# Reloads of token tiles issued behind the first transpose of probabilities, second pass of a flash attention kernel

## The chip, the cores and the metric

The kernel runs on the 8 cores of one Trainium2 chip. Every core runs the same program on its own 2048 of 16384 queries. The metric is the device time of one launch, that of the slowest core, in microseconds (us). Three runs of the kernel before took 2349.12, 2354.36 and 2360.74 us, median 2354.36 us.

## The reference

```python
x = x + _layernorm(attn(_layernorm(x)))   # one head of width 1024, 16384 tokens
x = x + _layernorm(ffn(_layernorm(x)))    # 1024 -> 4096 -> 1024

def attn(x, Wq, bq, Wk, bk, Wv, bv):
    q, k, v = x @ Wq.T + bq, x @ Wk.T + bk, x @ Wv.T + bv
    p = softmax(q @ k.T / sqrt(1024))
    return p @ v
def bitlinear(x, W, b):                   # both layers of ffn, gelu between them
    w = mean(abs(W)); Wq = clip(round(W / w), -1, 1) * w
    s = max(abs(x), axis=-1); xq = clip(round(x * 127 / s), -128, 127) * s / 127
    return xq @ Wq.T + b
```

## The kernel before

The products with Wq and Wk are merged into one matrix ahead of the loop (`m16`), so scores are products of prepared queries (`qs`) with normalised tokens, and the probabilities are multiplied with the same normalised tokens (`vr`), the projection by Wv coming last. A core thus holds one kind of tile of the sequence, a normalised token tile of 128 tokens x 1024 in float16.

**Slots.** The attention loop has 128 slots `s`, on every engine. In one slot 256 queries (halves a = 0 and 1) meet 1024 tokens. Eight token tiles make a group, four slots in a row (`s // 4` is the group) use it with four sets of queries. Slots 0 to 63 are the first pass over the sequence (1024 queries), slots 64 to 127 the second (the other 1024). The token tiles are counted in pairs, `kap` = 0 to 119. In the first pass a pair is loaded as float32, normalised by ScalarE into `vr`, transposed into the key buffer `kb` and stored in memory (`xn_scr`). In the second pass (`kap` >= 64) it is reloaded from `xn_scr` by `load_v`, two DMAs of 256 KB each. `vr` is a ring of 10 pairs; a reload writes over pair `kap - 10`. `ahead(s, 5)` is the pair reloaded in slot s, `s - 3` in slots 67 to 122, 56 pairs in all.

**TensorE** (PE) works through a slot in a written order: 28 matmuls of scores in seven strips of four (L577; seven and not eight by a Strassen-like scheme), and between them 32 matmuls of probabilities times tokens (`values`, L592), in four blocks of eight. Blocks (s-1, 0), (s-1, 1) and (s-1, 2) are done in slot s and (s-1, 3) in slot s+1. Blocks 0 and 1 need the first half's transposed probabilities (`pt[:, 0]`), blocks 2 and 3 the second half's (`pt[:, 1]`).

**VectorE and ScalarE** take maxima and combine strips; ScalarE takes the exponentials into `pbuf`, the first half late in its slot, the second half early in the next one (`a_exp`).

**SyncE** (SP) issues most DMAs, one after another: an instruction that waits holds up all behind it. In slot s its order is
1. `turn_p(s-1, 1)`, the second transpose of probabilities of the slot before (L1651 is its wait for the exponentials, L1654 the DMA);
2. if `ahead(s, 4)` is a multiple of 4: the two DMA transposes of that pair into `kb` (`turn`, L1600), behind a wait for its reload;
3. the reload `load_v(ahead(s, 5))` (waits L1612 and L1615, DMAs L1617);
4. the store of a quantised piece of the weights, `w8_scr` (L1696), in the slots that have one;
5. `turn_p(s, 0)`, the slot's first transpose of probabilities;
6. if `ahead(s, 5)` is not a multiple of 4: a wait for its reload (L1726) and its two transposes into `kb` (L1600).

**GpSimd** (POOL) does for each transposed pair four sums of keys (`sums`, L424 to L434), and behind them, in the same slot, issues loads of 1 MB of the feed-forward weights into `wstream` (`stream`, L448). In slots 60 to 77 these serve the sums of their absolute values on ScalarE (`absolute`, L1412), in slots 81 to 117 their quantisation on VectorE (L951, L957); 30 of these second loads are issued behind the sums of a slot.

`sums` of slot s works on pair `ahead(s, 4)`, which the slot before, or for multiples of 4 the same slot, has transposed.

Of the kernel before, what the change touches and what calls it, by code (L numbers as in the profile page):

```python
# [29 lines left out]
NKX = 64  # L30
# [42 lines left out]
def ahead(s, d):  # L73

    k = s + d
    if k < NKX:
        return k
    return k - 8 if 72 <= k < NK + 8 else -1
# [13 lines left out]
def token_tile(kap, b):  # L92

    return (kap // 4 % 16) * 8 + kap % 4 + 4 * b


def last_slot(kg):

    return 4 * (kg if kg < 14 else kg + 2) + 3


def pv_done(kap):

    return 4 * last_slot(kap // 4) + 4


def build_program():
# [23 lines left out]
    with ExitStack() as ctx:  # L131
# [252 lines left out]
        def vt(kap, b):  # L384
            return vr[:, ((kap + 8) % VR) * 2 + b, :]
# [9 lines left out]
        with nc.Block() as block:  # L395
# [1183 lines left out]
            def _(eng):  # L1579
# [10 lines left out]
                def load_x(kap):  # L1590
                    for b in range(2):
                        t = token_tile(kap, b)
                        eng.dma_start(out=xs(kap, b),
                                      in_=x_in[t * P:(t + 1) * P, :]).then_inc(x_here(kap)[0], 16)

                def turn(kap):

                    g = kap // 4
                    for b in range(2):
                        eng.dma_start_transpose(kb[g % 2][:, :, kcols(kap, b)],  # L1600
                                                vt(kap, b)).then_inc(s_k[kap % 8], 16)

                def store_x(kap):

                    for b in range(2):
                        eng.dma_start(out=xn_scr[token_tile(kap, b)],
                                      in_=vt(kap, b)).then_inc(s_xst[kap % 2], 16)

                def load_v(kap):

                    q = kap % 2
                    eng.wait_ge(p_pv, pv_done(kap - VR))  # L1612
                    if kap - VR < NST:
                        eng.wait_ge(s_xst[q], 32 * ((kap - VR) // 2 + 1))
                    eng.wait_ge(s_xst[q], 32 * ((kap - NKX) // 2 + 1))  # L1615
                    for b in range(2):
                        eng.dma_start(out=vt(kap, b),  # L1617
                                      in_=xn_scr[token_tile(kap, b)]).then_inc(s_v[q], 16)

                def store_zn(p, h):  # L1620
                    for a in range(2):
                        t = h * 8 + 2 * p + a
                        if h:
                            eng.wait_ge(d_zn, 2 * p + a + 1)
                        else:
                            eng.wait_ge(g_zn, 2 * p + a + 1)
                        eng.dma_start(out=zn_scr[t], in_=zn[:, a, :]).then_inc(s_zn, 16)
# [21 lines left out]
                def turn_p(s, a):  # L1649

                    eng.wait_ge(a_exp, 4 * s + 2 * a + 2)  # L1651
                    if s >= 2:
                        eng.wait_ge(p_pv, 4 * (s - 2) + 2 * a + 2)
                    eng.dma_start_transpose(pt[:, a, s % 2], pbuf[:, a, :]).then_inc(s_p[a], 16)  # L1654

                def load_z(t):

                    if t >= 2:
                        if t == 2:
                            eng.wait_ge(p_j0, 2)  # L1660
                        else:
                            eng.wait_ge(p_j, t - 2)
                    if t >= 8:
                        eng.wait_ge(s_zn, 16 * (t + 1) if t % 2 else 16 * (t + 2))
                    eng.dma_start_transpose(zt[:, t % 2], zn_scr[t]).then_inc(s_zt[t % 2], 16)

                def load_x2(t):

                    if t < 4:
                        eng.wait_ge(d_zn, 2 * (t // 2) + 2)  # L1670
                    else:
                        eng.wait_ge(d_y, t - 3)
                    eng.dma_start(out=x2(t),
                                  in_=x_in[t * P:(t + 1) * P, :]).then_inc(s_xr[t % 4], 16)

                for s in range(NS):
                    if s:
                        turn_p(s - 1, 1)
                    if 61 <= s < 65:
                        eng.wait_ge(p_m4, s)  # L1680
                        eng.dma_start(out=qs[:, s - 61, 0:4].rearrange("p a b q -> p (a b q)"),
                                      in_=q2_scr[:, s - 61, :]).then_inc(s_q2ld, 16)

                    kap = ahead(s, 4)
                    if 8 <= kap and kap % 4 == 0:
                        if kap >= NKX:
                            eng.wait_ge(s_v[kap % 2], 32 * ((kap - NKX) // 2 + 1))
                        eng.wait_ge(p_m4, last_slot(kap // 4 - 2) + 1)
                        turn(kap)
                    kap = ahead(s, 5)  # L1690
                    if kap >= NKX:
                        load_v(kap)
                    if s - 1 in QUANT:
                        i = QUANT[s - 1]
                        eng.wait_ge(d_wo, i + 1)
                        eng.dma_start(out=w8_scr[i], in_=wo[:, i % 2, :]).then_inc(s_wo[i % 2], 16)  # L1696
                    if s == 124:
                        eng.wait_ge(s_wo[0], 256)
                        eng.wait_ge(s_wo[1], 256)
                        eng.wait_ge(p_m4, 124)  # L1700
                    if s == 125:
                        eng.wait_ge(p_pv, 4 * 124)
                        eng.wait_ge(s_zn, 16 * 8)
                        load_z(0)
                        load_z(1)
                    if s >= 124:
                        for i in range(4 * (s - 124), 4 * (s - 124) + 4):
                            ec, half = divmod(i, 2)
                            dst = (w1a[:, ec] if ec < 7 else w1b)[:, half * 2048:half * 2048 + 2048]
                            eng.dma_start(out=dst, in_=w8_scr[i]).then_inc(s_w1, 16)  # L1710
                    if 64 <= s < 68:
                        store_zn(s - 64, 0)
                    if s == 127:
                        store_zn(0, 1)
                        load_x2(0)
                        load_x2(1)
                    if 8 <= kap < NKX:
                        eng.wait_ge(a_norm, 2 * kap + 2)
                        if kap + 2 < NKX:
                            load_x(kap + 2)  # L1720
                        if kap < NST:
                            store_x(kap)
                    turn_p(s, 0)
                    if 8 <= kap and kap % 4:
                        if kap >= NKX:
                            eng.wait_ge(s_v[kap % 2], 32 * ((kap - NKX) // 2 + 1))  # L1726
                        turn(kap)
# [74 lines left out]
```

## Time and profile before

| | |
|---|---|
| median of 3 runs | 2354.36 us |
| profiled execution, whole | 2364.58 us |
| its slowest core's span (core 0) | 2363.0 us |
| spans of the 8 cores | 2340.8 to 2363.0 us |
| mean granted TensorE clock, cores | 0.988 to 0.992 |
| PE busy | 96% |
| VectorE busy | 68% |
| ScalarE busy | 49% |
| POOL busy | 30% |
| DMA queue of SP and ACT, share of the 16 engines | 63.9% |
| DMA queue of POOL, share of the 16 engines | 10.4% |

The profile is one execution, read on core 0. Times of the rows count from that core's first instruction. Busy time is the time in which an engine had an instruction running; a wait is put down to what released it. The median of the runs is 10.2 us under the profiled execution.

### The profile page before, as it was taken

What the parts mean: (1) busy time and instruction counts of PE and PEld (TensorE: products, weight loads), DVE (VectorE), ACT (ScalarE), POOL (GpSimd) and SP (SyncE); (2) the same over time, 40 slices, a digit from 0 to 9 for tenths busy, and PEclk for the clock granted to TensorE, in tenths of its full rate; (3) what the DMA queues carried; (4) which work ended last, traced back from release to release, by engine and by line L of the source; (5) the groups of instructions that cost most, each with busy time, mean ns of one, the idle gap of its engine ahead of it and who ended that gap; (6) DMA issues with size and microseconds to landing.
All of it is one profiled execution on the core that took longest, in us unless ns stands there. A gap on an engine that the chain in (4) does not pass through costs nothing.

```text
span 2363.0 us, 39008 instructions; the slowest of 8 cores (2340.8 to 2363.0 us)
## 1 busy us (share of the span) xinstructions
PE 2274.5 (96%) x10468; PEld 1021.1 (43%) x10468; DVE 1610.9 (68%) x3582; ACT 1154.5 (49%) x2174; POOL 701.0 (30%) x694
## 2 busy tenths in 40 slices
PE   6899999999999999888999999999999899999997
PEld 2344444444444444333444444444444344444443
DVE  6557777777777765544477777877755777777774
ACT  5445555556555556555544434343434444444442
POOL 1334434343443432333334334444430000000000
PEclk9999999999999999999999999999999999999999
DMA  9849899878989768799989899999886644344322
GB/s 260 203 109 213 193 213 202 205 201 199 210 195 214 174 126 212 193 236 202 184 186 218 196 189 203 225 207 188 194 139 161 183 81 85 85 90 90 80 64 63
DMA packets 710422, 405.79 MB, mean 172 GB/s; under 512 B 634432, under 2 KB 634432, under 8 KB 705728
## 3 DMA queue, kind: packets, MB, share of 16 engines
q1 hardware_dynamic: 692544, 320.97, 63.9%
q0 software_dynamic: 15216, 71.85, 10.4%
q10 hardware_dynamic: 2448, 10.49, 1.1%
q8 instruction: 90, 1.47, 0.3%
q14 instruction: 124, 1.02, 0.1%
HBM read 197.67 MB, written 52.43 MB: 106 GB/s over the span
## 4 chain that ended last, share of the span: by engine, by line
PE 80%; DMA 7%; SPq 4%; DVE 3%; issue 3%; ACT 1%; POOL 1%; DVEq 0%; ACTq 0%; POOLq 0%
PE bank L592 31%; PE bank L577 27%; PE bank L706 9%; PE bank L695 9%; SPq L1600 3%; DMA pt<-pbuf 2%; PE bank L683 2%; DMA vr<-xn_scr 1%; DMA wstream<-w2t 1%; DMA kb<-vr 1%; PE bank L564 1%; DMA wstream<-w1t 1%; DMA zn_scr<-zn 1%; ACT pbuf L1377 0%; DVE z L875 0%
## 5 line engine op out<-in xcount | busy, mean ns | idle before, releaser
L592 PE MATMUL bank<-vr,pt 128*128 128x512 f16 x4096 | 973.0, 381 | 10.0 <-DMA pt<-pbuf 9.9
L592 PEld LDWEIGHTS bank<-vr,pt 128*128 128x128 f16 x4096 | 401.7, 98 | 500.9 <-issue 23.9
L875 DVE SCALAR_TENSOR_TENSOR z<-z,al,bank 128x512 f32<-128x512 f32 x480 | 358.4, 747 | 285.4 <-PE bank L592 279.1
L577 PE MATMUL bank<-kb,qs 128*128 128x512 f16 x2048 | 529.7, 381 | 23.4 <-ACT sc L1450 20.8
L1377 ACT ACTIVATE pbuf<-bank,nb,kcol 128x512 f16<-128x512 f32 x256 | 199.0, 777 | 607.6 <-DVE nb L890 607.0
L424 POOL TENSOR_TENSOR tb<-kb 128x512 f16<-128x512 f16 x120 | 141.2, 1177 | 880.6 <-DMA kb<-vr 864.8
L577 PE MATMUL bank<-tb,qs 128*128 128x512 f16 x1536 | 395.4, 380 | 4.0 <-DVE mh L1055 3.9
L577 PEld LDWEIGHTS bank<-kb,qs 128*128 128x128 f16 x2048 | 200.6, 98 | 268.5 <-issue 30.6
L577 PEld LDWEIGHTS bank<-tb,qs 128*128 128x128 f16 x1536 | 148.9, 98 | 190.5 <-issue 16.6
L695 PE MATMUL bank<-w1a,xqt 128*128 128x512 fp8e4 x896 | 216.5, 382 | 9.8 <-DMA xqt<-xqb 5.7
L1377 ACT ACTIVATE pbuf<-sc,nb,kcol 128x512 f16<-128x512 f32 x256 | 205.6, 803 | 0.0
L706 PE MATMUL bank<-w2a,hqt 128*128 128x512 fp8e4 x896 | 196.0, 379 | 1.8 <-DVE osb L1174 1.8
L503 POOL TENSOR_TENSOR rv<-rv,mhalf 128x1 f32<-128x1 f32 x48 | 27.7, 577 | 537.6 <-DVE rv L977 537.6
L1041 DVE CUSTOM_DVE_ANT_0 sc<-bank,sc 128x512 f32<-128x512 f32 x128 | 88.3, 690 | 112.1 <-PE bank L577 63.7
L1337 ACT ACTIVATE vr<-xb,vv 128x1024 f16<-128x1024 f32 x124 | 147.1, 1236 | 25.5 <-PE bank L592 13.2
L1450 ACT COPY sc<-bank 128x512 f32<-128x512 f32 x128 | 74.6, 583 | 170.1 <-PE bank L577 170.1
L427 POOL TENSOR_TENSOR tb<-kb,tb 128x512 f16<-128x512 f16 x120 | 141.4, 1179 | 17.2
L430 POOL TENSOR_TENSOR kb<-kb 128x512 f16<-128x512 f16 x120 | 143.8, 1198 | 0.0
L434 POOL TENSOR_TENSOR tb<-kb,tb 128x512 f16<-128x512 f16 x120 | 140.3, 1169 | 0.0
L695 PEld LDWEIGHTS bank<-w1a,xqt 128*128 128x128 f16 x896 | 87.8, 98 | 118.4 <-issue 15.1
L706 PEld LDWEIGHTS bank<-w2a,hqt 128*128 128x128 f16 x896 | 87.6, 98 | 107.8 <-issue 2.3
L1028 DVE TENSOR_REDUCE mh<-bank 128x1 f32<-128x512 f32 x128 | 88.5, 691 | 28.4 <-PE bank L577 16.4
(149 smaller groups left out, 2315.3 us busy)
## 6 DMA issues: line engine op xcount, KB each, us to landing
xb<-x_in SPq DMA_DIRECT2D x124, 512.0 KB, 5.6
wstream<-w1t POOLq DMA_DIRECT2D x32, 1024.0 KB, 7.1
wstream<-w2t POOLq DMA_DIRECT2D x32, 1024.0 KB, 7.7
xn_scr<-vr SPq DMA_DIRECT2D x112, 256.0 KB, 6.0
vr<-xn_scr SPq DMA_DIRECT2D x112, 256.0 KB, 4.1
w_scr<-wo SPq DMA_DIRECT2D x32, 256.0 KB, 4.2
z<-x_in SPq DMA_DIRECT2D x16, 512.0 KB, 5.1
y_out<-osb ACTq DMA_DIRECT2D x16, 512.0 KB, 5.2
```

Source lines behind the costliest of these rows:

```text
L424: eng.tensor_tensor(out=tt[:, 0, :, lo], in0=kk[:, 0:4, hi], in1=kk[:, 0:4, lo], op=ALU.subtract).then_inc(g_t, 1)
L427: eng.tensor_tensor(out=tt[:, 1, :, lo], in0=kk[:, 4:8, hi], in1=tt[:, 0, :, lo], op=ALU.subtract).then_inc(g_t, 1)
L430: eng.tensor_tensor(out=kk[:, 0:4, hi], in0=kk[:, 4:8, hi], in1=kk[:, 0:4, hi], op=ALU.subtract).then_inc(g_t, 1)
L434: eng.tensor_tensor(out=tt[:, 2, :, lo], in0=kk[:, 4:8, lo], in1=tt[:, 1, :, lo], op=ALU.subtract).then_inc(g_t, 1)
L577: mm = eng.matmul(out[:], qs[:, p, slot, i, :], src(i), start=(first and i == 0), stop=(i == 3), skip_group_check=True)
L592: mm = eng.matmul(ZB[b][:], pt[:, a, s % 2, kt, :], vt(kap, kt // 4)[:, half * 512:half * 512 + 512], start=(kt == 0), stop=(kt == 7))
L695: mm = eng.matmul(b[:], xqt[:, t % 2, e, :], w1(e, hg * 512), start=(e == 0), stop=(e == 7))
L706: mm = eng.matmul(bank[5 + half][:], hqt[:, t % 2, hc, :], w2(hc, half * 512), start=(hc == 0), stop=(hc == 31))
L875: eng.scalar_tensor_tensor(out=dst, in0=dst, scalar=al[:, a, s % 2:s % 2 + 1], in1=ZB[b][:], op0=ALU.mult, op1=ALU.add).then_inc(d_z, 1)
L1028: eng.reduce_max(out=block_max(s, 0, 0), in_=A[:], axis=AX).then_inc(dve, c.up())
L1337: eng.activation(out=vt(kap, b), in_=xs(kap, b), func=AF.Identity, scale=vv[:, q, 1, b:b + 1], bias=vv[:, q, 2, b:b + 1]).then_inc(a_norm, 1)
L1377: eng.activation(out=pbuf[:, a, blk * 512:blk * 512 + 512], in_=src, func=AF.Exp, scale=kcol[:, 0:1], bias=nb[:, a, s % 2:s % 2 + 1], accu ...
```

## The change

The reload of the pair is moved from step 3 of the list above to between steps 5 and 6: SP issues it behind the slot's first transpose of probabilities. Nothing else is changed; the reload is the same two DMAs with the same waits, and the wait for it and the transposes of the pair stay where they were.

```diff
@@ -1688,8 +1688,6 @@
                         eng.wait_ge(p_m4, last_slot(kap // 4 - 2) + 1)
                         turn(kap)
                     kap = ahead(s, 5)
-                    if kap >= NKX:
-                        load_v(kap)
                     if s - 1 in QUANT:
                         i = QUANT[s - 1]
                         eng.wait_ge(d_wo, i + 1)
@@ -1721,6 +1719,8 @@
                         if kap < NST:
                             store_x(kap)
                     turn_p(s, 0)
+                    if kap >= NKX:
+                        load_v(kap)
                     if 8 <= kap and kap % 4:
                         if kap >= NKX:
                             eng.wait_ge(s_v[kap % 2], 32 * ((kap - NKX) // 2 + 1))
```

## Rows read from the trace of the kernel before

**Rows 1.** The page, busy time by engine: us, share of the span, instructions.
```profile
PE 2274.5 (96%) x10468; PEld 1021.1 (43%) x10468; DVE 1610.9 (68%) x3582; ACT 1154.5 (49%) x2174; POOL 701.0 (30%) x694
```
**Rows 2.** Busy by stretch: length, PE PEld DVE ACT POOL (instructions), clock, DMA share, GB/s.
```profile
320.00:760.00 440.00, 439.48 (x2035) 198.08 (x2033) 322.59 (x843) 256.42 (x510) 174.22 (x168) 1.00 0.89 203
...
995.00:1195.00 200.00, 177.84 (x786) 78.00 (x784) 87.09 (x209) 102.94 (x203) 70.45 (x69) 0.94 0.92 204
1195.00:1720.00 525.00, 519.48 (x2402) 234.19 (x2401) 398.00 (x772) 211.87 (x521) 211.11 (x192) 1.00 0.92 200
```
**Rows 3.** Waits of PE, 995 to 1795: waited for, us in total, times, longest.
```profile
PE bank L577 <- ACT sc L1450: 15.8, 3, 6.6
PE bank L592 <- DMA pt<-pbuf: 9.1, 8, 2.8
```
**Rows 4.** Waits of SP's queue, 980 to 1720.
```profile
SPq L1651 <- ACT pbuf L1377: 215.4, 69, 12.8
SPq L1726 <- DMA vr<-xn_scr: 27.7, 17, 3.3
```
**Rows 5.** Timeline of PE, slot 118 and on: start, us, instruction.
```profile
1693.96 1.03 PE L577 MATMUL bank<-kb,qs 128*128 128x512 f16 x4
...
1706.91 1.03 PE L577 MATMUL bank<-kb,qs 128*128 128x512 f16 x4
...
1718.13 1.89 PE L592 MATMUL bank<-vr,pt 128*128 128x512 f16 x8
```
**Rows 6.** Timeline of SP, slots 118 and 119, no weight load beside them.
```profile
1703.75 1.23 SPq L1654 DMA_TRANSPOSE pt<-pbuf  x1
1705.08 2.67 SPq L1600 DMA_TRANSPOSE kb<-vr  x2
1708.74 1.23 SPq L1654 DMA_TRANSPOSE pt<-pbuf  x1
1710.12 0.95 SPq L1617 DMA_DIRECT2D vr<-xn_scr  x2
```
**Rows 7.** L1617, the two reload DMAs from 1710.1: us from issue to landing.
```profile
DMA to landing us min/median/max: 3.3/3.6/3.8
```
**Rows 8.** L1654, the transpose issued at 1708.74: us from issue to landing.
```profile
DMA to landing us min/median/max: 3.1/3.1/3.1
```
**Rows 9.** Timeline of SP, slot 98, a weight load beside it.
```profile
1446.67 2.61 SPq L1600 DMA_TRANSPOSE kb<-vr  x2
1449.45 4.94 SPq L1654 DMA_TRANSPOSE pt<-pbuf  x1
```
**Rows 10.** L1654, the transpose issued at 1449.45: us from issue to landing.
```profile
DMA to landing us min/median/max: 8.0/8.0/8.0
```
**Rows 11.** L1617, the reload of slot 97, beside the weight load of rows 12.
```profile
L1617 SPq DMA_DIRECT2D vr<-xn_scr x2: 692/724/757, 1424.7 to 1425.5; - x2
...
DMA to landing us min/median/max: 7.5/7.5/7.5
```
**Rows 12.** L448, the weight load of slot 97: duration ns, start.
```profile
L448 POOL DMA_DIRECT2D wstream<-w1t x1: 723/723/723, 1422.8 to 1422.8; - x1
```
**Rows 13.** Timeline of POOL, sums and weight load of slot 98.
```profile
1442.76 1.15 POOL L424 TENSOR_TENSOR tb<-kb 128x512 f16<-128x512 f16 x1 [11.13 <-DMA kb<-vr]
...
1447.37 0.75 POOL L448 DMA_DIRECT2D wstream<-w2t  x1
```
**Rows 14.** L448, the 30 weight loads issued from 1200 to 1720: us to landing.
```profile
DMA to landing us min/median/max: 5.6/7.1/9.6
```
**Rows 15.** Chain of waits, slots 72 to 74: start, us, what the time went to.
```profile
1086.05 4.61 DMA vr<-xn_scr
...
1092.64 8.12 DMA kb<-vr
...
1105.51 11.38 DMA wstream<-w2t
1118.97 0.48 ACT sc L1450
```

## The prediction

> **What bounds the kernel now.** I read the page's busy times first. PE is busy 96% of the span [rows 1], so a change on the DMA side can only give back the little that PE loses, or make PE lose more. The busy times by stretch say where it loses. In the middle of the first pass PE is busy 439.48 of 440 us. In the second pass there are two different stretches: from 995 to 1195 (slots 67 to 79) it is busy 177.84 of 200, and the granted clock is 0.94; from 1195 to 1720 it is busy 519.48 of 525 at clock 1.00, while the DMA engines are busy 0.92 of the time [rows 2]. The reader is to see there that the second stretch has PE as its only bound, and the first one has something else. The list of PE's waits names it: 15.8 us for a copy by ScalarE, 9.1 us for the transposed probabilities [rows 3]. That is all that I can find as a possible gain. The third thing to read is the queue of SP, because the change is only an order in it.
>
> An undisturbed slot lasts 1706.91 - 1693.96 = 12.95 us on PE [rows 5]. SP issues the slot's first transpose of probabilities at 1703.75, which is 9.8 us after the slot's start, when the exponentials are ready, then the two transposes of the pair, then at 1708.74 the second transpose of probabilities, then the reload for the next slot [rows 6]. So a reload goes out 3.2 us into a slot (1710.12 in the slot from 1706.91) and its turn comes behind that slot's first transpose, 9.8 + 1.4 us into it: it has 8 us. It lands 0.5 us (the second DMA's issue) + 3.8 = 4.3 us after its issue [rows 6, 7]. In 980 to 1720 SP waits for a reload at L1726 only 17 times, 27.7 us in all, while 215.4 us go to waits for exponentials, which is spare time [rows 4].
>
> The second transpose of probabilities lands 3.1 us after its issue, at 1711.84 [rows 6, 8], and PE reads it at 1718.13 [rows 5]. Its **margin** is 6.3 us. This is the number on which the forecast turns.
>
> **Part 1: what is removed.** Two DMA issues of 0.95 us in all go from ahead of the first transpose. SP has time there (215.4 us of waits for exponentials [rows 4]), so I take 0. The bounds of a gain: 0, and all of PE's waits for transposed probabilities, 9.1 us [rows 3], should the reload be what delayed them. The row speaks against that: the transpose at 1708.74 has the reload directly behind it and lands in 3.1 us all the same [rows 6, 8]. Credit taken: 2 us.
>
> **Part 2: what is added, a wait.** The reload is now issued right in front of the wait for itself. In the slots with `kap % 4` = 0 (14 of 56) no turn follows in the slot and nothing waits. In the other 42 slots SP stands at L1726 for the whole way of the reload, and behind it are queued the pair's two transposes, then the second transpose of probabilities, then the next slot's list. The time from the first transpose's issue to the second's is worked out so: 1.4 us for the first's issue (as from 1708.74 to 1710.12), 4.3 for the reload, 0.1 to see the semaphore, 2.8 for the two turns and what follows up to the next issue (as from 1446.67 to 1449.45 [rows 9]), in all 8.6. It is 1708.74 - 1703.75 = 5.0 now [rows 6]. The second transpose is late by 3.6 us, and its margin falls from 6.3 to 2.7 us. Undisturbed, all of it is hidden by PE's other work: cost 0 in the slots with no weight load beside them.
>
> **Part 3: the disturbed slots of the quantisation.** 30 loads of 1 MB are issued in slots 81 to 117, and 23 of these slots have a blocked turn; one load takes 7.1 us [rows 14]. What such a load does to its neighbours: the transpose at 1449.45 was issued 2.1 us behind one (1447.37 [rows 13]) and took 8.0 us instead of 3.1, +4.9 [rows 9, 10]; a reload issued 1.9 us behind one took 0.7 + 7.5 = 8.2 instead of 4.3, +3.9 [rows 11, 12]. Against a margin of 2.7 the first is a stall of 2.2 us, the second one of 1.2, both together one of 6.1, neither none. Which it is depends on when the weight load starts. POOL issues it behind four sums, 4.6 us after they start, and they start when the turn has landed [rows 13]. The turn lands later now: 9.8 + 1.4 + 4.3 + 0.1 + 1.3 + 3.1 = 20.0 us after its slot's start, the sums end 4.7 later, 11.8 us into the next slot, where the reload goes out at 11.2. So the weight load starts about with the reload and is nearly over (7.1 us) when the second transpose is issued at 18.4. The reload is then hit partly, the transpose hardly. I take 1.0 us a slot, close to the smaller of the two single hits: 23 x 1.0 = **23 us**. Bounds: 0 and 23 x 2.2 = 51.
>
> The reload's price beside a weight load decides here, so one rule is weighed. The row is the one of 8.2 us [rows 11], for a reload that came second. The Trainium skill, DMA: Bandwidth & Descriptors, section Queues, rings and completion order, says that each DMA engine goes round robin between the queue rows with work, a packet at a time. By that rule a reload that comes first shares the engines just as one that comes second, each such slot pays 1.2 us or a little more, and Part 3 would be some 28 us; no run here shows yet which of the two holds for a reload in front.
>
> **Part 4: the slots of the weight sums.** In slots 67 to 77 the chain of waits runs, in slots 72 to 74, through a reload (4.61 us), a turn of its pair (8.12), POOL's sums, a weight load (11.38) and ScalarE to its copy, which releases PE [rows 15]. This is the other bound named above, and the reload comes into it in every blocked slot, 8 of these. A turn later by 3.6 us makes the weight load later by as much, where POOL wasn't waiting for something else. Bounds: 0, and 8 x 3.6 = 29. The loop goes over two slots, 25.9 us, and PE already idles here; I take that two or three of the eight show in full: **8 us**.
>
> **The sum.** 23 + 8 - 2 = 29 us on the profiled execution's 2364.6 us, 2393.6 us. The median of the runs is 10.2 us under the profiled execution, and I forecast the median: 2354.4 + 29, rounded to **2383 us**, 1.2% slower.
>
> **The rivals.**
> A, hidden: the margin of 2.7 us and PE's present idle time take it all. For it: no undisturbed slot is hurt, and only 23 of 56 have a weight load beside them. Against it: 8 waits for transposed probabilities exist already, with the longer margin [rows 3]. It gives 2354 with 12 either way. To it belongs the case that the change does not do what it says, SP being so late that the reload went out next to the first transpose before; in slots 72 to 74 that was so [rows 15].
> B, faster: the reload no longer shares the engines with the second transpose issued just ahead of it and with the weight loads of the early part of the slot. Mechanism: transposes and weight loads land earlier in 995 to 1195, where PE is idle 22 us [rows 2]. It decides if the second transpose stays inside its margin in nearly all slots, and then returns 9.1 [rows 3] and a part of the 15.8 us: some 17 us, 2337.
> C, the SP queue becomes the bound: beside a weight load the transpose's issue itself took 4.94 us instead of 1.23 [rows 6, 9]. A blocked slot of SP then costs 1.4 + 8.2 + 2.8 + 4.9 = 17.3 us, more than 12.95, and the first transpose of the next slot is late too. 23 slots x 3 to 4 us is some 80 us: 2434. Against it: the next slot's first transpose is due only 9.8 us into the slot, and stalls of PE thin out the traffic.
>
> **How the numbers follow.** Forecast (12 to 55 us slower): 0.50. A: 0.28. B: 0.08. C: 0.14. A difference under 0.5%, 12 us, is about what a measurement of this kernel can't tell from none. Slower by more is the forecast and C, 0.64; within is A, 0.28; faster is B, 0.08. The range leaves out B's 0.08 and the far half of C: 2350 to 2425, which also holds the bounds of parts 3 and 4 for all but their joint end (51 + 29 = 80).
>
> **What would show it.** Right: SP's waits at L1726 for the reload go from 17 to about 42, and from 27.7 us to about 42 x 4 = 170; the second transpose is issued 8.6 us behind the first in clean slots; PE's waits for `pt<-pbuf` grow from 9.1 us to 25 or more, nearly all at block 2 of `values`; PE in 1195 to 1720 no longer 99% busy; the first pass and the feed-forward part unchanged. Wrong: if the reload lands within 3 us behind the first transpose, if weight loads fall elsewhere in the slot than worked out (then part 3 moves to either end), or if ScalarE's wait for `wstream` grows by more than PE's for `pt`.

## The result, and the profile after

The ratio of the changed kernel to the kernel before is 1.0114, 95% interval 1.0064 to 1.0165: slower by more than what separates it from no change. The kernel before took 2354.36 us (median of 5 runs), the changed one 2382.05, 2385.32 and 2392.65 us in the runs that compare with it; two further executions, in which one die ran at a lower clock, are left out. The forecast was 2383 us.

The first thing to read is the page of the changed kernel (slowest core, core 2): busy time by engine, and the group of matmuls that read the probabilities (busy, mean ns of one, idle before them, and what ended most of it).

```profile
PE 2275.0 (96%) x10468; PEld 1019.2 (43%) x10468; DVE 1614.6 (68%) x3582; ACT 1156.6 (49%) x2174; POOL 700.9 (29%) x694
...
L592 PE MATMUL bank<-vr,pt 128*128 128x512 f16 x4096 | 973.3, 381 | 37.9 <-DMA pt<-pbuf 37.6
```

PE does the same work (2275.0 us busy, 2274.5 in [rows 1]); what is new is idle time in front of it, put down to the transposed probabilities: 37.6 us, where the same row of the kernel before has 9.9:

```profile
L592 PE MATMUL bank<-vr,pt 128*128 128x512 f16 x4096 | 973.0, 381 | 10.0 <-DMA pt<-pbuf 9.9
```

Second, the busy times by stretch, columns as in [rows 2], with the last one moved by the 15 us by which this core's loop is longer:

```profile
320.00:760.00 440.00, 439.50 (x2034) 198.03 (x2033) 322.97 (x849) 254.91 (x510) 176.14 (x170) 1.00 0.88 204
...
995.00:1195.00 200.00, 181.00 (x800) 79.77 (x801) 90.63 (x218) 105.82 (x209) 66.44 (x66) 0.96 0.84 205
1195.00:1735.00 540.00, 515.59 (x2364) 229.46 (x2363) 396.43 (x759) 211.39 (x514) 212.06 (x192) 1.00 0.87 191
```

The first pass is as it was (439.50 of 440). The stretch in which PE was the only bound now has 24.4 us of its idle time; it had 5.5 [rows 2]. And the DMA engines are less busy there than before, 0.87 against 0.92, so over the whole stretch they are not what runs out; what single transfers do to each other is read below.

Third and fourth, the waits of PE and of SP's queue (waited for, us in total, times, longest):

```profile
PE bank L592 <- DMA pt<-pbuf: 36.5, 23, 4.7
PE bank L577 <- ACT sc L1450: 6.0, 1, 6.0
PE bank L577 <- DVE mh L1055: 4.1, 6, 1.1
```
```profile
SPq L1726 <- DMA vr<-xn_scr: 152.9, 39, 7.6
SPq L1651 <- ACT pbuf L1377: 119.0, 47, 13.3
SPq L1687 <- DMA vr<-xn_scr: 14.6, 9, 3.8
```

SP stands at the wait for its own reload 39 times and 152.9 us, where it was 17 times and 27.7 [rows 4]; its spare time, the wait for exponentials, shrinks from 215.4 to 119.0 us.

Fifth, the timeline of SP in a slot with no weight load beside it (slot 118, which starts at 1705.84):

```profile
1715.63 1.24 SPq L1654 DMA_TRANSPOSE pt<-pbuf  x1
1717.02 0.95 SPq L1617 DMA_DIRECT2D vr<-xn_scr  x2
1721.20 2.78 SPq L1600 DMA_TRANSPOSE kb<-vr  x2
1724.13 2.07 SPq L1654 DMA_TRANSPOSE pt<-pbuf  x1
```

The second transpose follows the first by 1724.13 - 1715.63 = 8.5 us (5.0 in [rows 6]). Sixth, slot 90, beside a weight load (it starts at 1322.28):

```profile
1332.28 1.24 SPq L1654 DMA_TRANSPOSE pt<-pbuf  x1
1333.70 1.62 SPq L1617 DMA_DIRECT2D vr<-xn_scr  x2
1339.09 4.99 SPq L1600 DMA_TRANSPOSE kb<-vr  x2
1344.24 1.23 SPq L1654 DMA_TRANSPOSE pt<-pbuf  x1
```

Here it is 12.0 us. The weight load, its landing time, that of the transpose issued at 1344.24, and the matmul of PE that waits for it:

```profile
L448 POOL DMA_DIRECT2D wstream<-w1t x1: 568/568/568, 1336.4 to 1336.4; - x1
...
DMA to landing us min/median/max: 7.8/7.8/7.8
```
```profile
DMA to landing us min/median/max: 3.2/3.2/3.2
```
```profile
1347.65 1.67 PE L592 MATMUL bank<-vr,pt 128*128 128x512 f16 x7 [0.51 <-DMA pt<-pbuf]
```

The transpose lands in 3.2 us, undisturbed, and PE stands for it all the same, because it went out too late. What made it late is in the rows above it: the reload took 5.4 us to 1339.09, and the issue of the pair's two transposes took 4.99 us instead of 2.78.

**Slots, all cores.** PE's matmuls sorted into slots give each slot's length; its excess over 12.95 us, summed and averaged over the eight cores, says where the time went. Slots 67 to 78: 20.8 before, 25.1 after. Slots 79 to 118: 6.6 before, 27.5 after. Slots 119 to 126: 3.9 and 5.3. Together +26.6 us; the mean span of the cores grew by 24.3 (2349.5 to 2373.8).

**Waits and clock.** The 20.9 us that slots 79 to 118 gained are not all waits. PE's waits there grew by 15.5 us on the mean of the cores (5.0 to 20.6), and its busy time for the same matmuls by 5.4 us. Core 2 shows how, first in PE's timeline, then in the busy times of 1542 to 1546 (columns as above, the clock third from the end):

```profile
1541.16 2.65 PE L592 MATMUL bank<-vr,pt 128*128 128x512 f16 x8 [3.11 <-DMA pt<-pbuf]
1543.60 1.91 PE L577 MATMUL bank<-kb,qs 128*128 128x512 f16 x4
...
1542.00:1546.00 4.00, 4.00 (x12) 1.50 (x11) 0.75 (x1) 1.19 (x4) 3.59 (x4) 0.57 0.55 149
```

PE waited 3.11 us for the transposed probabilities, and then four matmuls of scores took 1.91 us instead of 1.03 [rows 5]: for 3.4 us from 1542.1 the granted clock is 0.5, the lower of its two levels (1.2 and 2.4 GHz); 0.57 is the mean of the 4 us shown. Slots 79 to 118 of the changed kernel have 16 such stretches of 3.4 or 6.8 us on the eight cores, 8.1 us a core; the kernel before has one in all. Fourteen of the 16 begin within 1.2 us of the end of a wait of PE. (The busy times of the two pages, 2275.0 and 2274.5 us, do not show this, as core 0 of the kernel before had more of the low clock ahead of slot 79: 0.94 in 995 to 1195 against 0.96.)

### The profile page after: what moved, and what is told of

It reads as the page before. It is cut to its first block, busy times and chain, and to the rows that moved or that the text cites. A ratio compares the mean times of both kernels' runs of the same rounds, so it can differ in the third digit from the quotient of the medians.

```text
span 2380.5 us, 39008 instructions; the slowest of 8 cores (2365.5 to 2380.5 us)
## 1 busy us (share of the span) xinstructions
PE 2275.0 (96%) x10468; PEld 1019.2 (43%) x10468; DVE 1614.6 (68%) x3582; ACT 1156.6 (49%) x2174; POOL 700.9 (29%) x694
## 4 chain that ended last, share of the span: by engine, by line
PE 73%; DMA 10%; SPq 5%; DVE 5%; issue 4%; ACT 2%; POOL 0%; DVEq 0%; ACTq 0%; POOLq 0%
PE bank L592 27%; PE bank L577 23%; PE bank L706 9%; PE bank L695 9%; DMA vr<-xn_scr 4%; DMA pt<-pbuf 4%; SPq L1600 3%; PE bank L564 2%; PE bank L683 2%; SPq L1654 1%; ACT pbuf L1377 1%; DVE wo L957 1%; PE bank L525 1%; DVE wo L951 1%; DVE z L875 1%
## 5 line engine op out<-in xcount | busy, mean ns | idle before, releaser
L592 PE MATMUL bank<-vr,pt 128*128 128x512 f16 x4096 | 973.3, 381 | 37.9 <-DMA pt<-pbuf 37.6
L577 PE MATMUL bank<-kb,qs 128*128 128x512 f16 x2048 | 529.6, 381 | 14.4 <-ACT sc L1450 11.9
L695 PE MATMUL bank<-w1a,xqt 128*128 128x512 fp8e4 x896 | 216.8, 382 | 10.9 <-DMA xqt<-xqb 6.9
L1337 ACT ACTIVATE vr<-xb,vv 128x1024 f16<-128x1024 f32 x124 | 147.0, 1235 | 20.8 <-PE bank L592 13.2
L434 POOL TENSOR_TENSOR tb<-kb,tb 128x512 f16<-128x512 f16 x120 | 144.0, 1200 | 0.0
```

The source lines that it names most:

```text
L434: eng.tensor_tensor(out=tt[:, 2, :, lo], in0=kk[:, 4:8, lo], in1=tt[:, 1, :, lo], op=ALU.subtract).then_inc(g_t, 1)
L577: mm = eng.matmul(out[:], qs[:, p, slot, i, :], src(i), start=(first and i == 0), stop=(i == 3), skip_group_check=True)
L592: mm = eng.matmul(ZB[b][:], pt[:, a, s % 2, kt, :], vt(kap, kt // 4)[:, half * 512:half * 512 + 512], start=(kt == 0), stop=(kt == 7))
L695: mm = eng.matmul(b[:], xqt[:, t % 2, e, :], w1(e, hg * 512), start=(e == 0), stop=(e == 7))
L1337: eng.activation(out=vt(kap, b), in_=xs(kap, b), func=AF.Identity, scale=vv[:, q, 1, b:b + 1], bias=vv[:, q, 2, b:b + 1]).then_inc(a_norm, 1)
```

## The experiments

The **theory**: the reload's way is now a wait in SP's queue ahead of the second transpose of probabilities, and where a weight load makes that way longer, PE reads the transpose before it is there. The **rival**: the reload's new place costs by its traffic, beside the turns and the weight loads, wait or no wait. The measures are the ratio to the kernel before, and, sharper, PE's waits for `pt<-pbuf` in slots 80 to 118 on the mean of the cores: 2.1 us before, 17.4 after.

**e2 and e3: the change in one stretch alone.**

```diff
-                    if kap >= NKX:
+                    if kap >= NKX and s >= 80:      # e3: s < 80
                         load_v(kap)
...
                     turn_p(s, 0)
+                    if kap >= NKX and s < 80:       # e3: s >= 80
+                        load_v(kap)
```

> The reload is moved in slots 67 to 79 alone (10 of the 42 blocked slots, where the chain of waits runs through weight loads and ScalarE). By the forecast's part 4 it costs 8 us (0 to 29), ratio 1.003; the traces show 4 us more idle time of PE in these slots on the mean of the cores, ratio 1.002. Rival (most of the loss sits here): ratio 1.007 or more.

Measured: 1.0038 (1.0024 to 1.0053). The excess of slots 67 to 78 is 25.4 us against 20.8, that of 79 to 118 stays at 6.1. (Slots 67 to 79 have nine blocked slots, not ten.)

> The reload is moved in slots 80 to 122 alone. By the forecast's part 3 it costs 23 us less a credit of 2, ratio 1.009; the traces show 21 us more idle time of PE in slots 79 to 118. Rival (most of the loss sits in slots 67 to 79): ratio 1.004 or less.

Measured: 1.0165 (1.0068 to 1.0262). Its interval decides little, as two cores lost 30 us in the first pass, which the edit doesn't touch. The slots tell it: 28.9 us of excess in 79 to 118 (6.6 before), 21.0 in 67 to 78. So the loss divides as in the changed kernel, some 22 us and, by e2, some 5.

**e8 and e9: the weight loads of the quantisation cut to an eighth**, once in the changed kernel, once in the one before.

```diff
+                    if n >= 32:
+                        src, dst = w1t[0:P, 0:256], wstream[:, n % 2, 0:256]
                     eng.dma_start(out=dst, in_=src).then_inc(s_ws[n % 2], 16)
```

> Changed kernel in which the weight loads of the quantisation (the second 32) bring 128 KB instead of 1 MB each; the rest of their tiles is not loaded, so the quantised weights are not the reference's. Pair with e9. Theory (a blocked slot costs only beside a weight load): the gap between the two transposes falls from 10.9 to about 8.5 us in all slots, PE's waits for transposed probabilities in slots 80 to 118 fall from 17 us to under 5, and of the change's cost only some 4 to 8 us of slots 67 to 79 are left: this one over e9 1.001 to 1.004. Rival (the blocked queue costs in every slot): over e9 1.008 or more.

> Kernel before in which the weight loads of the quantisation bring 128 KB instead of 1 MB each; the rest of their tiles is not loaded, so the quantised weights are not the reference's. Theory: the kernel before is little hurt by them, PE waits 5 us in slots 80 to 118 in all and at most that is gained: ratio 0.996 to 1.001. Rival: the weight loads cost the kernel before more than 10 us, ratio below 0.995.

Measured: 1.0011 (0.9977 to 1.0045) and 0.9980 (0.9945 to 1.0016), so e8 over e9 is 1.003, with both intervals overlapping. The slots decide. Excess of slots 79 to 118: 0.6 us in e8 on the mean of the cores, 4.7 in e9. PE waits 0.0 us for probabilities in slots 80 to 118 of e8. The list of waits of SP in e8, from 1180 to 1780, shows that the queue is blocked as before (L1728 is the wait for the reload in this kernel):

```profile
SPq L1653 <- ACT pbuf L1379: 142.0, 57, 6.8
SPq L1728 <- DMA vr<-xn_scr: 115.1, 34, 4.3
```

34 blocked slots, 115.1 us of waits, and nothing reaches PE up to slot 118 (on this core one wait of 3.7 us comes later). This is the forecast's margin: 8.6 us between the transposes fit, and it takes a neighbour to go beyond. With the neighbours gone the moved reload even does a little better than the old place, 0.6 us against 4.7. The pair refutes that a blocked queue costs in every slot. It does not separate wait from traffic, as it takes away the partner of both.

In slots 67 to 78, where the weight loads are whole, the excess is 32.0 us in e8 against 21.6 in e9, more than the 4 us between the two full kernels. It is no clean measure of the change: PE's waits are 12.5 us there in e8 and 15.4 in e9, and the rest is busy time at a lower granted clock, 0.89 on the mean of the cores against 0.96.

**e6 and e7: the second transpose held.** The kernel before, with reload and turns in their old order. What is queued behind the held transpose goes out later with it, the slot's reload first of all.

```diff
                     if s:
+                        if 67 <= s - 1 < 123 and (s - 4) % 4:
+                            eng.wait_ge(p_m6, s + 1)     # e7: p_pv, 4 * (s - 1) + 1
                         turn_p(s - 1, 1)
```

> Kernel before, reload and turns at their old places; in the 42 slots in which the change blocks the queue, the second transpose of probabilities waits for a strip of the next slot (TensorE's fourth), so that it goes out about 18.1 us after its slot's start, 8.4 behind the first, as in the changed kernel's slots without a weight load. Nothing else is later. My theory (the lateness of the second transpose is the cost, and it costs only beyond its margin): at this lateness little, PE's waits for transposed probabilities in slots 80 to 118 rise from 2 to 4 to 12 us, ratio 1.001 to 1.006. Rival (traffic of the moved reload is the cost): no rise, ratio 1.000.

Measured: 1.0010 (0.9980 to 1.0040). The transposes are 8.5 us apart, PE's waits for probabilities 3.3 us: as good as nothing, a little under the low end expected. The excess of slots 79 to 118 is 9.9 us (6.6 before).

> The same with the hold longer: the second transpose waits for the next slot's first block of probabilities times tokens of its own slot, so that it goes out about 20.7 us after its slot's start, 10.9 behind the first, as in the changed kernel's slots beside a weight load, here in all 42 slots. Theory: it lands at 23.8 at the earliest, where PE reads it at 24.2, so every disturbance beyond 0.3 us is a stall; PE's waits for transposed probabilities in slots 80 to 118 rise to 15 to 35 us, ratio 1.008 to 1.020. Rival (traffic): ratio 1.000 to 1.003.

Measured: 1.0333 (1.0268 to 1.0399), well beyond what was expected, and by another way. PE's waits for probabilities are 31.1 us, but only 4.9 of them are for block 2, which the held transpose feeds. 26.2 are for block 0 of the next slot. The timeline of SP shows it (slot after a hold):

```profile
1313.88 1.24 SPq L1654 DMA_TRANSPOSE pt<-pbuf  x1
1315.22 6.22 SPq L1600 DMA_TRANSPOSE kb<-vr  x2
1328.35 1.23 SPq L1654 DMA_TRANSPOSE pt<-pbuf  x1
1329.74 0.95 SPq L1617 DMA_DIRECT2D vr<-xn_scr  x2
1330.79 0.36 SPq L1698 DMA_DIRECT2D w_scr<-wo  x1
1331.64 3.01 SPq L1654 DMA_TRANSPOSE pt<-pbuf  x1
```

Held to 1328.35, the second transpose has the reload, the store and the next slot's first transpose (1331.64) behind it, and the latter goes out late: in the median 11.2 us after its slot's start, 9.9 in the kernel before. That is rival C's mechanism (the queue as the bound). In the changed kernel it does not occur: all 17.4 us there are for block 2, 0.0 for the others. So e7, at the changed kernel's distance of some 11 us, is not that kernel's stall and puts no price on it. Its excess of slots 79 to 118 is 64.5 us, of which 41 are waits and 23 busy time, mostly at a lower granted clock (1.7 before).

**e1 and e5: no wait ahead of the second transpose, by turning each pair in the next slot**, behind it; e1 with the reload at its new place, e5 at its old one.

```diff
-                    if 8 <= kap and kap % 4 == 0:
+                    if 8 <= kap and (kap % 4 == 0 or kap >= NKX):
                         if kap >= NKX:
                             eng.wait_ge(s_v[kap % 2], 32 * ((kap - NKX) // 2 + 1))
-                        eng.wait_ge(p_m4, last_slot(kap // 4 - 2) + 1)
+                        if kap % 4 == 0:
+                            eng.wait_ge(p_m4, last_slot(kap // 4 - 2) + 1)
                         turn(kap)
...
-                    if 8 <= kap and kap % 4:
-                        if kap >= NKX:
-                            eng.wait_ge(s_v[kap % 2], 32 * ((kap - NKX) // 2 + 1))
+                    if 8 <= kap < NKX and kap % 4:
                         turn(kap)
```

> Changed kernel, but in the second pass every pair is turned in the next slot, behind the second transpose of probabilities, so nothing waits for the reload in the slot that issues it. The reload's new place stays. My theory (the wait for the reload in front of the second transpose is what costs): the second transpose goes out when its exponentials are ready, about 5 us behind the first, PE's waits for transposed probabilities fall from 37 us (changed kernel) to under 9, and the time is that of the kernel before or less, ratio 0.990 to 1.002. Rival (the reload's new place costs by its traffic, beside the turns and weight loads): ratio stays at 1.008 or more.

> Kernel before (reload in front of the first transpose), with every pair of the second pass turned in the next slot, behind the second transpose of probabilities. Pair with e1: the two differ by the reload's place alone, with no wait for it in the slot in either. My theory: both within 0.3% of each other, this one 0.990 to 1.000 of the kernel before, as the turns no longer stand in front of the second transpose. Rival (place of the traffic): this one is faster than e1 by 0.8% or more.

Measured: e1 1.0097 (1.0067 to 1.0127), e5 1.0038 (0.9986 to 1.0090). The expectation of e1 missed in its ratio and was met in its waits: PE's waits for probabilities in slots 80 to 118 fall to 1.9 us. Another wait took the place. PE's list from 1180 to 1780 in e1:

```profile
PE bank L577 <- DVE mh L1055: 16.7, 18, 4.1
PE bank L592 <- DMA pt<-pbuf: 5.4, 1, 5.4
```

PE now stands for VectorE (12.8 us on the mean of the cores, 2.6 before). The later turn moves POOL's sums, from 7.8 us into the slot to 11.1 in the median, with some into the next slot's start, where VectorE quantises. (In e5 it is 9.6 us into the slot, and PE waits 9.1 us for VectorE.) Groups of 1195 to 1720, first in e1, then in the kernel before (busy, mean ns of one):

```profile
L957 DVE SCALAR_TENSOR_TENSOR wo<-wstream,wsc,wo 128x1024 fp8e4<-128x1024 f32 x63 | 94.2, 1496 | 6.6
L951 DVE TENSOR_SCALAR wo<-wstream,wsc 128x1024 fp8e4<-128x1024 f32 x63 | 69.3, 1101 | 4.6 <-DMA w_scr<-wo 4.6
L434 POOL TENSOR_TENSOR tb<-kb,tb 128x512 f16<-128x512 f16 x38 | 56.6, 1489 | 0.0
```
```profile
L957 DVE SCALAR_TENSOR_TENSOR wo<-wstream,wsc,wo 128x1024 fp8e4<-128x1024 f32 x64 | 88.0, 1375 | 6.7
L951 DVE TENSOR_SCALAR wo<-wstream,wsc 128x1024 fp8e4<-128x1024 f32 x64 | 52.1, 814 | 0.0
...
L434 POOL TENSOR_TENSOR tb<-kb,tb 128x512 f16<-128x512 f16 x40 | 47.2, 1179 | 0.0
```

The same quantisation step takes 1101 ns instead of 814, and POOL's last sum 1489 instead of 1179. When they meet, both are slower: over all cores in slots 80 to 117 of e1, L951 takes 747 ns in the mean where no sum of keys runs beside it and 1248 ns where one covers more than 70% of it; L434 takes 1154 ns with no quantisation step beside it and 1810 with one. The Trainium skill, GPSIMD Engine Reference, section Specifications, says that GpSimd shares its SBUF interfaces with VectorE, with contention where VectorE's instruction has two SBUF inputs or runs in a 2-port mode. The rows agree for L957, which reads two tiles; L951 reads one, and no run here shows its mode. That the slowing of single steps is what makes VectorE late was not tried by itself.

e1 and e5 are 0.6% apart where 0.3% at most was expected, with intervals that overlap. The slots are clearer: 21.0 us of excess in 79 to 118 against 14.4. But the reload's place is not all that differs. SP's waits for it ahead of the later turn, from 980 to 1795, in e1 and then in e5:

```profile
SPq L1687 <- DMA vr<-xn_scr: 42.8, 24, 3.9
```
```profile
SPq L1687 <- DMA vr<-xn_scr: 0.3, 1, 0.3
```

In e1 the wait has moved behind the second transpose; it no longer delays that one, but it delays the turn and the sums behind it.

**e10 and e12: the changed kernel's place, a slot earlier.** In e10 the reload behind the first transpose is the next slot's pair; in e12 the same, but for the pairs whose place in the ring is not free then, which stay where the kernel before has them.

```diff
                     turn_p(s, 0)
-                    if kap >= NKX:
-                        load_v(kap)
+                    nxt = ahead(s, 6)
+                    if nxt >= NKX and nxt % 4 != 2:      # e10: without the second term
+                        load_v(nxt)
```

> Changed kernel, but the reload that is issued behind the slot's first transpose is that of the next slot's pair, one slot ahead. So place and traffic of the reload are the changed kernel's, and the turn that follows finds its pair landed, one slot (13 us) after its issue. One pair in four has to wait in the queue for its place in the ring, up to about 16.4 us after the slot's start, before the second transpose. Theory (the wait for the reload is the cost): the two transposes are 5 to 6.5 us apart in the median, PE's waits for transposed probabilities in slots 80 to 118 under 5 us instead of 17, ratio to the kernel before 0.997 to 1.003. Rival (place and traffic are the cost): 1.008 or more.

Measured: 1.0179 (1.0154 to 1.0205), no better than the changed kernel run beside it (e11, 1.0147), and PE waits 22.7 us for probabilities in slots 80 to 118 where under 5 were expected. The expectation left out that the turns are queued behind the ring's wait too. SP's waits from 980 to 1795:

```profile
SPq L1651 <- ACT pbuf L1377: 219.1, 57, 12.0
SPq L1612 <- PE bank L592: 72.4, 14, 6.1
```

The wait for the reload is gone, and a wait for the ring's place has come instead, 14 times and 72.4 us. In those slots (`s % 4` = 0) the transposes are 12.2 us apart in the median and PE waits for them in 7 of 10. So e10 does not isolate the place, and e12 was made.

> Changed kernel's place for the reload with neither wait: three pairs in four are reloaded behind the first transpose of the slot before, where their place in the ring is free; the fourth, whose place is not, stays in front of its own slot's first transpose, as in the kernel before. So 3 of 4 reloads run at the changed kernel's place in the slot, and all turns find their pair landed. Theory (the wait is the cost): the transposes are 5 to 6 us apart, PE waits under 5 us for transposed probabilities in slots 80 to 118, ratio 0.997 to 1.004. Rival (place and traffic have a cost of their own, as the two kernels without the block that differ in it, 1.0097 and 1.0038, suggest): PE waits 6 us or more there, ratio 1.005 to 1.010.

Measured: 1.0071 (1.0039 to 1.0103), inside the rival's range, while the waits for probabilities are the theory's: 4.9 us in slots 80 to 118, under 5, instead of 17.4. The transposes came less close than expected: in the median 4.7, 7.2 and 8.2 us apart in the three kinds of blocked slots (`s % 4` = 0, 1, 2), not 5 to 6; the issues of the turns are still stretched beside weight loads (4.7 us for the two in the median, 2.7 without). The excess of slots 79 to 118 is 17.3 us (27.5 in the changed kernel, 6.6 before). PE's list from 1180 to 1780 in e12:

```profile
PE bank L592 <- DMA pt<-pbuf: 9.2, 3, 5.2
PE bank L577 <- DVE mh L1055: 7.0, 7, 1.8
```

7.8 us on the mean of the cores are waits for VectorE. So neither theory alone holds for this kernel: taking the wait away takes away 12.5 of 17.4 us of the stall, and with three reloads in four at the new place a cost is left, which shows as VectorE's lateness once the queue is not blocked.

**e11: the changed kernel again**, beside e10.

> The changed kernel once more, beside the one that issues the reload a slot ahead. Theory and rival alike: ratio 1.007 to 1.016 to the kernel before.

Measured: 1.0147 (1.0117 to 1.0177); PE waits 19.0 us for probabilities in slots 80 to 118. The excess is 30.3 us in slots 79 to 118 and 30.3 in 67 to 78.

None of the versions beats the kernel before.

## Why the forecast held, and where it did not

**The whole.** 2383 us was forecast, 1.2% slower; 1.1% was measured, and the three comparable runs have 2385 in the middle. That the sum is this close is luck in part: two of its terms are near by other ways than the forecast's, as said below. Rival A (hidden) and B (faster) are out: the interval begins at 1.0064. Rival C exists, and e7 shows its price, but the change does not reach it.

**The margin (part 2).** The step is confirmed: 8.6 us between the transposes were worked out, 8.5 read in slot 118, 8.4 in the median of the undisturbed blocked slots of all cores. That this costs nothing by itself is shown twice, by e6 (8.5 us apart, 1.0010) and by e8 (34 blocked slots, no stall). The changed kernel has a control of its own as well: in the slots where the reload is moved and no turn waits (`s % 4` = 3) PE waits 1.0 us for the second half's probabilities, in the other three kinds of slots 6.6, 6.6 and 3.2 us. And of the blocked slots of 79 to 117, the 5.5 a core that have no weight load beside them bring 0.0 us of waits for the second half, the 23.5 that have one 16.4 us.

The 6.3 us themselves are the margin of a quiet slot. Over the blocked slots of 80 to 117 on all cores the second transpose of the kernel before lands 8.4 us into the next slot in the median, not 4.9 as in slot 118 (1711.84 - 1706.91), and PE reads it at 11.2 (1718.13 - 1706.91): the median margin was 2.8 us. In the changed kernel the median landing is at 11.2 us, which leaves none.

**The disturbed slots (part 3).** 23 us were forecast, 20.9 measured in slots 79 to 118 (27.5 - 6.6). The place and the kind of the loss are right, its size is so by two errors that cancel. The stall is 16.4 us in 23.5 slots, 0.7 us a slot and not 1.0. The forecast took a stall to cost its own length and put the clock at nothing; the lower granted clock after the stalls adds most of the 5.4 us of busy time. "The reload is then hit partly, the transpose hardly" holds: beside a weight load the reload takes 4.5 us in the median instead of 3.8, the second transpose 3.2 to land. But the distance of the transposes grew from 8.4 to 10.9 us, by 2.5, and only 0.7 of it is the reload. 1.6 is the way from the pair's second transpose to the next issue, 3.1 us instead of 1.5. That the weight load stretches it is shown by e8: with the loads cut, the pair's two issues take 2.6 us in the median of the slots beside one, with the whole loads 4.3. The forecast kept the 2.8 us of the turns as a constant, though [rows 9] had an issue of 4.94 us in it, which was used for rival C alone. So the failed steps are the constant 2.8 us for the turns beside a weight load and the clock left out. The 1.0 us a slot was a choice between the ends and not worked out from its parts.

**The rule on the engines' turns.** A reload ahead of a weight load would pay like one behind it, and part 3 would be 28 us. In slots 80 to 118 of the changed kernel, over all cores, 87 reloads have their weight load issued up to 3 us behind them: 4.0 us in the median, against 3.9 of those with none beside. The 23 that come up to 3 us behind a weight load take 7.2. So the consequence did not come, 21 us and not 28. The round robin between queue rows that the Trainium skill states (DMA: Bandwidth & Descriptors, section Queues, rings and completion order) is not refuted by that: a weight load moves its first packet 1.6 us after its issue in the median, and a reload ahead of it has a part of its way behind it by then.

**The weight sums (part 4).** 8 us were forecast, 4.3 read in the slots of the changed kernel, 4.6 in e2; in e11, where the granted clock is lower (0.92 in these slots against 0.96), it is 9.5, so the term is known to a few us only and 8 is not refuted. The path is. By the forecast the later turn makes the weight load late, then ScalarE's copy, for which PE waits. But PE's waits for that copy fell in slots 67 to 79, from 10.8 us on the mean of the cores to 7.5 (6.1 in e2), and ScalarE's waits for `wstream` fell too, on the slowest cores from 32.1 to 15.7 us. What grew is the wait for the transposed probabilities, all at block 2: from 3.9 us to 9.7 (11.1 in e2). The failed step is the chain through weight load and ScalarE; in these slots the loss comes as in part 3, by the second transpose of probabilities.

**The credit (part 1).** 2 us. PE's waits for block 0 went from 0.5 us to 0.0 in slots 80 to 118; a gain beyond that was not seen. Slots 119 to 126 cost 1.4 us, which no step had.

**What stays open.** e12 keeps 10.7 us of excess in slots 79 to 118 over the kernel before, with the wait gone. 5 us of it are waits for VectorE, 3 for probabilities, and the rest busy time of PE; why three reloads in four at the new place make VectorE later was not settled. In the changed kernel itself PE's waits for VectorE are as before (2.7 us against 2.6), so that cost is not added to its stall but would come in its place.

## What to carry to other kernels

A DMA and the wait for it, side by side in an in-order queue, cost not the transfer but the lateness of whatever is queued behind them: measure that one's margin (landing to first use) and compare, over many slots and not in a quiet one. Here 3.6 us against a quiet slot's margin of 6.3 were free, and the same order with disturbed neighbours cost 1%. A stall of PE can cost more than its length: 15.5 us more of waits came with 5.4 us more of busy time. A wait removed by shifting work into the next slot is not removed until the engines that follow (here VectorE and GpSimd) have been looked at in their new overlap.

## What was not expected of the hardware

The issue of a DMA transpose is itself stretched beside a 1 MB load: 4.99 us for two in slot 90 against 2.78 in slot 118, on a queue in which everything waits behind it, while the landing of the transpose that follows stays at 3.2 us. VectorE's and GpSimd's instructions slow each other: 747 to 1248 ns for L951 and 1154 to 1810 for L434 where they overlap in e1. And the granted clock of TensorE fell to 0.5 for 3.4 or 6.8 us behind 14 of the waits of the changed kernel's slots 79 to 118.
